# A staging tile of 512 columns instead of 1024, and four sets of per-unit scalars instead of two

### What does this kernel compute?

```python
def act_quant(x):
    scale = 127.0 / clip(max(abs(x), axis=-1), 1e-05)
    return clip(round(x * scale), -128.0, 127.0) / scale
def weight_quant(w):
    scale = 1.0 / clip(mean(abs(w)), 1e-05)
    return clip(round(w * scale), -1.0, 1.0) / scale
def bitlinear(x, w, b):
    return einsum('bsd,fd->bsf', act_quant(rmsnorm(x)), weight_quant(w)) + b
...
h = layernorm(x) * (1 + cb) + sb              # D = 1024
h = gelu(bitlinear(h, w1, b1))                # 1024 -> 4096
x = x + gb * bitlinear(h, w2, b2)             # 4096 -> 1024
```

### What was edited?

The staging tile wstage shrinks from 1024 to 512 columns, and the two loops that use it take twice as many passes of half the width: the quantisation of the weights (s_q) and that of h_act (s_q2). The quantisation of the 1024-wide input of w1 (s_q1) no longer goes through wstage; it works in h2_sb itself. The per-unit tiles c2, iacol and iar exist four times instead of twice.

```diff
--- before.py
+++ after.py
@@ -1180,16 +1180,16 @@
         with contextlib.ExitStack() as SB:
             w1q = [sb(f"w1q{i}", (128, FF), BF16, SB) for i in range(8)]
             w2q = [sb(f"w2q{i}", (128, D), BF16, SB) for i in range(32)]
-            wstage = sb("wstage", (128, 1024), F32, SB)
+            wstage = sb("wstage", (128, 512), F32, SB)
             qc = sb("qc", (128, 10), F32, SB)
             h_act = sb("h_act", (128, FF), BF16, SB)
             h2_sb = sb("h2_sb", (128, D), F32, SB)
             q1_bf = sb("q1_bf", (128, D), BF16, SB)
             q1f = [sb(f"q1f{i}", (128, 128), BF16, SB) for i in range(8)]
             q2f = [sb(f"q2f{i}", (128, 128), BF16, SB) for i in range(16)]
-            c2p = [sb(f"c2_{i}", (128, 20), F32, SB) for i in range(2)]
-            iacol = [sb(f"iacol{i}", (128, 1), BF16, SB) for i in range(2)]
-            iarp = [sb(f"iar_{i}", (1, 128), BF16, SB) for i in range(2)]
+            c2p = [sb(f"c2_{i}", (128, 20), F32, SB) for i in range(4)]
+            iacol = [sb(f"iacol{i}", (128, 1), BF16, SB) for i in range(4)]
+            iarp = [sb(f"iar_{i}", (1, 128), BF16, SB) for i in range(4)]
             bnst = sb("bnst", (128, 48), F32, SB)
 
             def quant_weights(tensors, dram_name, nch, width, scale_slot, do_gb):
@@ -1241,7 +1241,7 @@
                                   in_=psQ[:, 8:10])
                 b.stage("vector", s_bc2, reads=("psQ",), writes=("smallc",))
 
-                nseg = (width + 1023) // 1024
+                nseg = (width + 511) // 512
                 segw = width // nseg
                 for fc in range(nch):
                     for sg in range(nseg):
@@ -1303,7 +1303,7 @@
                 ti, s = divmod(u, NSUB)
                 r0 = ti * T
                 tpar = ti % 2
-                up = u % 2
+                up = u % 4
                 c2 = c2p[up]
                 cn = f"c2_{up}"
                 ia_row = iarp[up]
@@ -1388,16 +1388,16 @@
                 b.stage("vector", s_cs1, reads=(cn, "smallc"), writes=(cn,))
 
                 def s_q1(e, c2=c2, up=up):
-                    e.tensor_scalar(out=wstage[:, 0:D], in0=h2_sb[:],
+                    e.tensor_scalar(out=h2_sb[:], in0=h2_sb[:],
                                     scalar1=col(c2, 11), scalar2=MAGIC,
                                     op0=ALU.mult, op1=ALU.add)
                     e.tensor_copy(out=iacol[up][:], in_=col(c2, 14))
                     e.drain()
-                    e.tensor_scalar(out=q1_bf[:], in0=wstage[:, 0:D],
+                    e.tensor_scalar(out=q1_bf[:], in0=h2_sb[:],
                                     scalar1=MAGIC, scalar2=None,
                                     op0=ALU.subtract)
                 b.stage("vector", s_q1, reads=("h2", cn),
-                        writes=("q1", "wstage", f"iac{up}"))
+                        writes=("q1", "h2", f"iac{up}"))
 
                 def s_iat(e, up=up):
                     e.transpose(psT[0:1, 0:128], iacol[up][:], ident[:])
@@ -1508,15 +1508,15 @@
                 b.stage("vector", s_cs2, reads=(cn, "smallc"), writes=(cn,))
 
                 def s_q2(e, c2=c2):
-                    for hh in range(4):
-                        hs = hh * 1024
-                        e.tensor_copy(out=wstage[:], in_=h_act[:, hs:hs + 1024])
+                    for hh in range(8):
+                        hs = hh * 512
+                        e.tensor_copy(out=wstage[:], in_=h_act[:, hs:hs + 512])
                         e.drain()
                         e.tensor_scalar(out=wstage[:], in0=wstage[:],
                                         scalar1=col(c2, 11), scalar2=MAGIC,
                                         op0=ALU.mult, op1=ALU.add)
                         e.drain()
-                        e.tensor_scalar(out=h_act[:, hs:hs + 1024], in0=wstage[:],
+                        e.tensor_scalar(out=h_act[:, hs:hs + 512], in0=wstage[:],
                                         scalar1=MAGIC, scalar2=None,
                                         op0=ALU.subtract)
                         e.drain()
```

### What did one profiled run look like?

One profiled execution on the slowest core, in us unless ns is written; L12 is line 12 of the kernel. 1 busy time (PEld: TensorE's weight loads), 2 busy tenths in 40 slices (PEclk: granted clock), 3 DMA queues, 4 the chain that ended last, 5 costly groups with the idle time before them and its releaser, 6 DMA issues.

```text
span 6734.6 us, 46886 instructions; the slowest of 8 cores (6712.0 to 6734.6 us)
## 1 busy us (share of the span) xinstructions
PE 2733.6 (41%) x12096; PEld 1413.0 (21%) x12096; DVE 3828.9 (57%) x8958; ACT 1912.6 (28%) x3579; POOL 26.2 (0%) x53
## 2 busy tenths in 40 slices
PE   5613233323332333233423320045655655655655
PEld 5401122212211222121211210012222222222222
DVE  0136756675667556765576548964454554554553
ACT  0005433543344334433443330011111112112111
POOL 0000000000000000000000000000000000000000
PEclk9995566556655665566656655567777777777777
DMA  2120000000000000000000023000000000000000
GB/s 95 56 74 1 13 13 13 13 1 13 13 13 1 13 13 13 1 13 13 13 1 13 7 57 62 0 7 13 19 13 13 19 13 13 19 13 13 19 10 10
DMA packets 31696, 122.99 MB, mean 18 GB/s; under 512 B 4756, under 2 KB 6565, under 8 KB 29382
## 3 DMA queue, kind: packets, MB, share of 16 engines
q1 hardware_dynamic: 24486, 98.95, 4.1%
q0 software_dynamic: 6944, 21.05, 1.9%
HBM read 106.95 MB, written 34.08 MB: 21 GB/s over the span
## 4 chain that ended last, share of the span: by engine, by line
DVE 47%; PE 20%; DVEq 9%; ACT 8%; issue 6%; DMA 5%; ACTq 5%; SPq 0%; POOL 0%; POOLq 0%
PE psY L41 11%; DVE are_bf L1012 5%; DVEq L324 5%; ACTq L324 5%; DVE zz L875 5%; DVE aim_bf L1018 4%; PE psZ L41 4%; PE psMC L41 2%; DVE nbuf L979 2%; DVE c L1466 2%; DVE bnst L1464 2%; ACT sin_bf L988 2%; PE psT L41 2%; DVE aim_bf L1003 2%; DVE wstage L1515 1%
## 5 line engine op out<-in xcount | busy, mean ns | idle before, releaser
L41 PE MATMUL psZ<-pw_sb,sel_sb 32*128 32x256 f32 x256 | 146.6, 686 | 1321.9 <-DVEq L324 851.8
L41 PE MATMUL psY<-w2q,q2f 128*128 128x512 bf16 x2048 | 555.6, 436 | 110.8 <-ACTq L324 110.8
L41 PE MATMUL psY<-w1q,q1f 128*128 128x512 bf16 x2048 | 552.1, 418 | 55.4 <-ACTq L324 55.3
L1574 DVE SCALAR_TENSOR_TENSOR xo_sb<-psY,c,x_sb 128x512 f32<-128x512 f32 x64 | 45.1, 746 | 928.2 <-PE psY L41 928.2
L41 PE MATMUL psZ<-hbf,win 128*128 128x256 bf16 (+1 forms) x2176 | 309.9, 303 | 243.6 <-ACTq L324 241.7
L41 PE MATMUL psY<-are_bf,bd_sb 128*128 128x256 bf16 x512 | 130.9, 410 | 654.2 <-ACTq L324 644.3
L1012 DVE TENSOR_TENSOR_SCAN are_bf<-are_bf,ncar_re 128x256 bf16<-128x256 bf16 x512 | 375.2, 733 | 16.3 <-issue 1.4
L1018 DVE TENSOR_TENSOR_SCAN aim_bf<-aim_bf,ncar_im 128x256 bf16<-128x256 bf16 x512 | 372.1, 727 | 0.0
L41 PEld LDWEIGHTS psZ<-pw_sb,sel_sb 32*128 32x128 f32 x256 | 66.2, 310 | 1380.6 <-issue 1377.5
L41 PE MATMUL psT<-identb,iacol 128*1 128x128 bf16 x64 | 16.9, 264 | 812.9 <-DVEq L324 812.9
L1445 ACT ACTIVATE h_act<-psY,c 128x512 bf16<-128x512 f32 x256 | 176.0, 687 | 548.7 <-PE psY L41 540.4
(11 more groups left out here) (216 smaller groups left out, 5673.7 us busy)
## 6 DMA issues: line engine op xcount, KB each, us to landing
wmstg<-wmod SPq DMA_DIRECT2D x8, 3072.0 KB, 11.1
x_sb<-x SPq DMA_DIRECT2D x32, 512.0 KB, 5.9
xmid<-xo_sb SPq DMA_DIRECT2D x32, 512.0 KB, 3.3
x_sb<-xmid SPq DMA_DIRECT2D x32, 512.0 KB, 4.1
out<-xo_sb SPq DMA_DIRECT2D x32, 512.0 KB, 2.9
w1q<-w1T POOLq DMA_DIRECT2D x8, 1024.0 KB, 24.4
w2q<-w2T POOLq DMA_DIRECT2D x32, 256.0 KB, 5.7
win<-in_proj_w POOLq DMA_DIRECT2D x8, 520.0 KB, 6.3
```

The source lines that it names most:

```text
L41: r = _a(*args, **kw)
```

### How long did it take before?

| | us |
|---|---|
| median of 2 runs (6735.61 to 6739.38) | 6737.49 |
| the profiled execution's own time | 6736.13 |
| its span, slowest core | 6734.6 |
| VectorE busy in the span | 3828.9 (57%) |
| TensorE matmul busy | 2733.6 (41%) |
| ScalarE busy | 1912.6 (28%) |
| stretch 4150 to 4200 us (weights are quantised): VectorE busy | 44.65 of 50.00 |
| stretch 4400 to 4490 us: VectorE, TensorE busy | 61.94, 30.11 of 90.00 |

### What happened to the run time?

New time over old: 1.0069, so slower.

The changed kernel takes 6781.04 us (median of 9 runs, 6777.09 to 6788.65) against 6734.61 us before: ratio 1.0069, 95% interval 1.0058 to 1.0079. It is slower by 0.7%, 46 us, which lies within the 2% band. The forecast was 6770 us.

A forecast was written before the change was run, and what follows sets the result against it. In the second phase VectorE and TensorE take turns, VectorE's waits ending last. Terms: -152 (units), +100 (unit splits), +91 (weight splits) = +39 us, 6776 us, given as 6770 because part of a split may hide; range 6705 to 6830.

The forecast's parts named there:

- The gain: Units: with four c2 the next front fills VectorE's wait for TensorE; 4.9 us a unit, over 31 units 152 us.
- The loss: Staging passes: each 1024-wide pass becomes two of 512; 100 us in the units, 91 us in the weight quantisation.
- The price of a split: Passes on VectorE: each split costs about 0.24 us, 0.06 more with a scalar column; weights about 0.26 with stage ends.
- the terms: Whole kernel: -152 us from the units' earlier statistics, +100 us unit splits, +91 us weight splits; +39 us, 6776 us.
- The 6 us: Whole kernel: 6776 lowered to 6770 us, as the split's price is an upper figure if the fixed part hides.
- The splits: Weight quantisation and units: 352 splits, 91 us, and twelve a unit, 100 us; the full 191 us alone would give 6928 us.

### Why was the prediction right?

**The main cause.** The prediction set a gain against a loss. The gain: with four copies of c2, the tile of a unit's scalars, the next unit's front (its layernorm, statistics and quantisation on VectorE) no longer waits for this unit's residual add. The loss: every pass of 1024 columns through the staging tile is split into two of 512. Both are there, and the loss is the larger one. The narrow passes alone made the kernel 198.8 us slower (6934.32 us). Four c2 tiles alone made it 142.9 us faster (6592.63 us). Together they are 46 us slower (6781.04 us). Halving the staging tile turns 736 passes of 1024 columns into 1472 of 512, all on VectorE where nothing else hides them: in the weight quantisation TensorE has nothing to do (no matmul from 4110 to 4230 us in the trace before), and in the units TensorE's transposes wait for the quantised h_act.

**The price of a split.** The prediction took a split for the fixed part of an instruction (0.16 us) and the gap between dependent ones (0.08 us), with 0.06 more for a scalar column, about 0.26 us in all. The cast of 1024 columns took 0.694 us and the cast of 512 took 0.427, so two halves cost 0.16 us more, plus the gap. The weight quantisation grew from 325.5 to 415.0 us, 0.25 us a split, where 91 us were forecast and 89.5 came; in the unit the quantisation of h_act grew by 3.17 us, where 3.1 were forecast.

The Trainium skill, VectorE: DVE Perf Modes, § The TRN2 errata, puts the fixed term of a VectorE instruction at about 150 cycles. As an estimate from figures of that page of the Trainium skill, 512 float32 columns at two a cycle would take (150 + 256) / 0.96 = 423 ns; the trace has 427 ns and agrees. The same section of the Trainium skill advises tiles of at least 512 elements; at 512 this kernel still lost 199 us, because the passes form a chain on the engine that ends last.

**The gain from four c2.** The prediction said that the next unit's front stood behind the residual add only because of the shared c2, and that the statistics could then start with the last GELU, 4.9 us earlier. With four c2 tiles alone that interval fell from 18.42 to 13.70 us (4.72 on the mean, 4.96 on the median), and the unit from 71.57 to 66.92. Only about 5 us of the 17 us front were gained. The rest had been running beside the w1 matmuls and the GELUs already, and what replaces it is a wait of 12.29 us for the last GELU. With four c2 alone the 928 us of idle time before the residual add fell by 511 us, and 143 of them reached the end.

**What the sum missed.** The forecast was +39 us by the terms, given as +33; measured +46. The 6 us were taken off because a split's price might be partly hidden. It was not: the splits came at their full price. The gain was put at 152 us and is 143 alone. The mean interval gains 4.72 us and not 4.96, mainly because the last unit, which has no next front, had nothing to gain (its interval was already 13.7 us), and because some intervals of the kernel before were 18.35 us and not 18.7.

The splits were put at 191 us and are 199 alone. VectorE's part of them is 89.8 us in the weights and 32 x 3.10 us in the units, 189 us, as forecast. The rest lies elsewhere: the trace begins the weight quantisation 4.6 us later, and the stretch from the end of the quantisation to the residual add, in which VectorE waits for TensorE, grew from 29.14 to 29.37 us a unit, 7 us in all. That stretch follows the clock granted in it. Its mean there is 0.780 before, 0.775 with the splits alone, and 0.783 in the changed kernel, where the stretch is 29.06 us. In the changed kernel it alternates: about 28.5 us at 0.80 in one unit, about 29.6 us at 0.77 in the next. So the two effects together cost 9.5 us less than their sum of 55.9, and 31 x 0.31 us of this stretch account for that; what sets the clock was not tried by itself. The prediction had no term for it. Its gain was 9 us too high and its splits 8 us too low, which would have made +56, and this interplay brought the result back to +46: that the sum came as near as 7 us is in part luck.

**Which parts of the change did the work.** The quantisation of w1's input in h2_sb instead of wstage, and the extra copies of iacol and iar, brought nothing that the run with c2 alone did not have. The best kernel measured is that one, with 1024-wide staging and four c2: 142.9 us under the kernel before, 188 us under the changed one.

### What carries over to other kernels?

When passes form a dependent chain on the engine that ends last, price a split as the duration of two halves minus that of the whole, plus the gap, and multiply by the count, also in the stages before the main loop: here they held 45% of the 199 us. When a tile with one or two copies orders the work, ask what still ends last once it is freed; 17 us moved out of the way here, and only the 5 us by which they outlasted the other engines came back. If passes must be narrower, put the halves side by side between waits where there is room: with both halves issued between the same two drains a split cost 0.09 us here, with a dependence and a drain after each half 0.27. The run that did so kept the staging tile 1024 columns wide, so this is no way to shrink the tile itself.

### What did the runs show of the hardware that was not expected?

Two independent VectorE instructions with no wait between them overlap. Two casts of 512 columns take 0.76 us together in the kernel that issues the two halves of each pass side by side, where one alone takes 0.427: the second starts about 0.34 us after the first. The Trainium skill, VectorE: DVE Perf Modes, § The DRAIN you can't avoid, reports that eight copies took as long with a semaphore after the last only as with one after each, and also says that a next instruction that is not held starts earlier. Here the second is seen: from a cast to the next instruction, which depends on it and stands behind a drain, it is 0.51 us from start to start (5475.97 to 5476.48 in the changed kernel); in a pair without either it is 0.34.

The clock that TensorE was granted differs with the order on VectorE, unit by unit. The first w1 matmuls of the next unit in the kernel before, after its transposes, from TensorE's timeline:

```profile
5462.37 0.27 PE L41 MATMUL psT<-identb,iacol 128*1 128x128 bf16 x1 [5.92 <-DVEq L324]
5463.16 1.01 PE L41 MATMUL psT<-identb,q_bf 128*128 128x128 bf16 x8 [0.53 <-ACTq L324]
5465.90 3.57 PE L41 MATMUL psY<-w1q,q1f 128*128 128x512 bf16 x8 [1.73 <-ACTq L324]
```

The same in the changed kernel:

```profile
5460.23 0.22 PE L41 MATMUL psT<-identb,iacol 128*1 128x128 bf16 x1
5461.95 0.61 PE L41 MATMUL psT<-identb,q_bf 128*128 128x128 bf16 x8 [1.51 <-ACTq L324]
5464.29 1.89 PE L41 MATMUL psY<-w1q,q1f 128*128 128x512 bf16 x8 [1.73 <-ACTq L324]
```

Before, TensorE waited 5.92 us for the front and took 3.57 us for the eight matmuls, near the pace of the 1.2 GHz level. Now the transposes follow the w1 matmuls without that wait, and the same eight take 1.89 us, at the 2.4 GHz level. That holds for about every other unit: in the next one (from 5533.43 us) they take 3.09 us, behind the same order of work, so a missing wait alone does not keep the clock up. In the kernel before nearly all units take 3.2 to 3.6 us. The granted clock from 5680 to 5820 us, in the view of stretches (length, busy PE us and count, clock, DMA share, GB/s), before and after:

```profile
5680.00:5820.00 140.00, 83.66 (x351) 0.77 0.05 16
```

```profile
5680.00:5820.00 140.00, 79.78 (x360) 0.79 0.05 16
```

It is worth almost nothing here: these matmuls run beside VectorE's statistics, and the w2 matmuls, which are waited for, kept their mean (436 ns before, 434 after). In the kernel with four c2 tiles and the halves side by side these first eight take 1.89 us in nearly every unit, and there the w2 matmuls take 441 ns: a higher clock in the one stretch went with a lower one in the stretch that counts.
